# Layer zero's last steps and layer one's first sequence, reordered on all engines

## What was changed

At the end of layer zero: GpSimd and VectorE take the scaling and normalising of the first two sequences a step earlier in the last body, one half of VectorE's `first_branch(1)` in step 5 and the other in step 6; the last low part of the gated output is computed by VectorE (`low_gated`) instead of GpSimd; the first sequence's transpose goes ahead of the last `attend`; TensorE's four filling matmuls are dropped. The biases `bq` and `bk` are loaded at the start of layer zero, and the scaled `bqm` is computed in step 1 of its last body (`query_biases`). In layer one: the first sequence's keys are projected to another PSUM bank than its queries, so `keys` there waits for `queries` no more; sequences 2 to 7 are centred by ScalarE (scale and bias of an activation, with the bias `-mean * rstd` from VectorE's `minus_mean`) instead of GpSimd; several short operations change places; and the second sequence's first scores come before the first one's last transposes.

```diff
         wqkv = ksb("wqkv", [P, CH, QKVR], F32)
+        bq = ksb("bq", [P, CH], F32)
+        bk = ksb("bk", [P, CH], F32)
+        row_i = ksb("row_i", [P, 2], I32)
+        par = ksb("par", [P, 2], F32)
+        bqm = ksb("bqm", [P, 2, CH], F32)
...
+            sp.dma_start(bq[:], bq_d).then_inc(wqkv_in, 16)
+            sp.dma_start(bk[:], bk_d).then_inc(wqkv_in, 16)
             sp.wait_ge(cleared, 16)
...
+                    if last and s == 3:
+                        first_roots(0)
                     if last and s == 4:
-                        first_roots(0)
                         split_qkv(0)
+                        first_add(0)
                     if last and s == 5:
+                        first_roots(1)
                         split_qkv(1)
-                        first_add(0)
                     if last and s == 6:
-                        first_roots(1)
                         first_power()
+                        first_centre()
                     if last and s == 7:
-                        first_centre()
                         first_add(1)
...
+            pool.iota(row_i[:], pattern=[[0, 2]], base=0, channel_multiplier=1).then_inc(rows_numbered, 1)
             steps(0)
...
-            split_gated(STEPS - 1, BODY - 1)
             add_squares(STEPS - 1, BODY - 1)
...
             steps(STEPS // BODY - 1, True)
+            first_high_x(0)
             square(STEPS - 1, BODY - 1)
             high_gated(STEPS - 1, BODY - 1)
-            for b in range(2):
-                first_high_x(b)
+            first_high_x(1)
 
...
+            def low_gated(t, s):
+
+
+                dve.wait_ge(gated_high, t + 1)
+                dve.tensor_tensor(gated_lo[:, s % 2, :], gated[:], gated_hi[:, s % 2, :].bitcast(F32),
+                                  ALU.subtract).then_inc(gated_split, 1)
 
...
-            def first_branch(g):
+            def first_branch(g, t0, t1):
 
                 dve.wait_ge(rms_first_done, g + 1)
-                for m in range(GT * g, GT * g + GT):
+                dve.wait_ge(acc_done, 2 * (STEPS - BODY + 2 * g + 2))
+                for m in range(GT * g + t0, GT * g + t1):
                     last = dve.scalar_tensor_tensor(acc[:, m, :], acc[:, m, :], rms_first[:, m:m + 1], g16[:, m, :],
                                                     ALU.mult, ALU.mult)
-                last.then_inc(branch_first_done, 1)
+                if t1 == GT:
+                    last.then_inc(branch_first_done, 1)
+
+            def query_biases():
+
+
+                dve.wait_ge(rows_numbered, 1)
+                dve.tensor_scalar(row_i[:, 0:2], row_i[:, 0:2], 4, 1, ALU.logical_shift_right, ALU.bitwise_and)\
+                    .then_inc(parity, 1)
+                dve.wait_ge(parity, 1)
+                dve.tensor_scalar(par[:, 1:2], row_i[:, 1:2], 0.25, None, ALU.mult).then_inc(parity, 1)
+                dve.tensor_scalar(par[:, 0:1], row_i[:, 0:1], -0.25, 0.25, ALU.mult, ALU.add).then_inc(parity, 1)
+                dve.wait_ge(wqkv_in, 48)
+                dve.wait_ge(parity, 3)
+                for m in range(2):
+                    dve.tensor_scalar(bqm[:, m, :], bq[:], par[:, m:m + 1], None, ALU.mult)
 
...
                     for j in range(4):
-                        if last and s in (4, 6) and j == 3:
+                        if last and s in (3, 5) and j == 3:
                             dve.wait_ge(scored, 4 * t + 4)
-                            first_squares(s // 2 - 2)
+                            first_squares(s // 2 - 1)
                         decays(t, j, 2 * it + s % 2)
...
                         low_queries(t + 1)
-                    else:
-                        first_branch(1)
+                    if last and s == 6:
+                        first_branch(1, BT, GT)
                     if s >= 2 or not first:
                         accumulate(t - 2, (s - 2) % BODY, 0)
...
+                    if last and s == 1:
+                        query_biases()
+                    if last and s == 3:
+                        first_branch(0, 0, GT)
                     if last and s == 5:
-                        first_branch(0)
-                    if last and s == 6:
                         first_moments()
+                        first_branch(1, 0, BT)
                     if s == BODY - 1 and not last:
...
             steps(STEPS // BODY - 1, True)
+            first_low_x(0)
             gates(STEPS - 1, BODY - 1)
+            accumulate(STEPS - 2, BODY - 2, 0)
+            low_gated(STEPS - 1, BODY - 1)
+            accumulate(STEPS - 2, BODY - 2, 1)
             int8_layer(STEPS // BODY - 1, BODY - 1)
-            for u in range(2):
-                accumulate(STEPS - 2, BODY - 2, u)
-            for b in range(2):
-                first_low_x(b)
+            first_low_x(1)
             for u in range(2):
                 accumulate(STEPS - 1, BODY - 1, u)
...
                         attend(t - 1, (s - 1) % BODY)
-                    scores(t, s // 2 - 2 if last and s in (4, 6) else None)
+                    scores(t, s // 2 - 1 if last and s in (3, 5) else None)
...
                 steps(it)
             steps(STEPS // BODY - 1, True)
+            first_turn_x(0)
             attend(STEPS - 1, BODY - 1)
             for u in range(2):
                 back(STEPS - 2, BODY - 2, PAIRS - 2, u)
-            for b in range(2):
-                first_turn_x(b)
+            first_turn_x(1)
             sum_squares(2 * GT, 3 * GT)
-            fill(4)
             for u in range(2):
                 back(STEPS - 1, BODY - 1, PAIRS - 1, u)
             sum_squares(3 * GT, TILES)
...
+    def key_bank(b):
+
+        return bank[5][:, 0:SEQ] if b == 0 else bank[0][:, SEQ:2 * SEQ]
+
...
         def power(b):
-            pool.wait_ge(var_done, b - 1)
+            pool.wait_ge(var_done, b - 1 + (b > 2))
             pool.tensor_tensor(rstd[:, 2 * b:2 * b + 2], var[:, 2 * b:2 * b + 2], half[:, 0:BT], ALU.pow)\
                 .then_inc(rstd_done, 1)
 
-        def centre(b):
-            pool.wait_ge(rstd_done, b - 1)
-            for i in range(2 * b, 2 * b + BT):
-                pool.tensor_scalar(acc[:, i, :], x[:, i, :], mv[:, i, 0:1], rstd[:, i:i + 1],
-                                   ALU.subtract, ALU.mult).then_inc(xn_done, 1)
-
...
+        power(2)
         roots()
-        power(2)
-        centre(2)
+        power(3)
         pool.memset(chosen[:], 0.0)
         pool.memset(vm[:], 0.0).then_inc(tabled, 1)
-        power(3)
-        centre(3)
         tables()
         pool.wait_ge(tabled, 3)
         spread_values(0)
         for b in range(FIRST, BATCHES):
             add_branch(b)
             power(b)
-            centre(b)
             if b == FIRST + 1:
                 spread_values(1)
...
         def constants():
 
-            dve.wait_ge(consts, 8)
-            dve.memset(one[:], 1.0).then_inc(biases, 1)
-            dve.tensor_scalar(row_i[:, 0:2], row_i[:, 0:2], 4, 1, ALU.logical_shift_right, ALU.bitwise_and)\
-                .then_inc(consts, 1)
-            dve.wait_ge(consts, 9)
-            dve.tensor_scalar(par[:, 1:2], row_i[:, 1:2], 0.25, None, ALU.mult).then_inc(consts, 1)
-            dve.tensor_scalar(par[:, 0:1], row_i[:, 0:1], -0.25, 0.25, ALU.mult, ALU.add).then_inc(consts, 1)
-            dve.tensor_copy(numberf[:], number[:]).then_inc(consts, 1)
-            dve.wait_ge(w_in, 64)
-            dve.wait_ge(consts, 12)
-            for m in range(2):
-                dve.tensor_scalar(bqm[:, m, :], bq[:], par[:, m:m + 1], None, ALU.mult).then_inc(biases, 1)
-            dve.wait_ge(biases, 3)
+            dve.wait_ge(consts, 7)
+            dve.memset(one[:], 1.0)
+            dve.tensor_copy(numberf[:], number[:])
 
...
+        def minus_mean(b):
+            dve.wait_ge(rstd_done, b - 1 + (b > 2))
+            s = slice(2 * b, 2 * b + BT)
+            dve.scalar_tensor_tensor(centre_by[:, s], mv[:, s, 0], -1.0, rstd[:, s], ALU.mult, ALU.mult)\
+                .then_inc(centre_known, 1)
 
...
 
+        moments(2)
         squares()
-        moments(2)
+        queries(0, 0)
         constants()
-        queries(0, 0)
         moments(3)
+        minus_mean(2)
         values(0)
+        layer0_branch(FIRST)
         maxima(0)
         queries(0, 1)
-        layer0_branch(FIRST)
+        minus_mean(3)
         for b in range(BATCHES):
...
                         low_x(p + 1)
+                if b == 0 and 1 <= m <= BATCHES - FIRST:
+                    minus_mean(FIRST + m - 1)
+                if (b, m) == (0, TWOS - 1):
+                    queries(1, 0)
+                    maxima(g + 1)
                 copy_turns(g)
...
-                    if m == later(b)[0] + 1:
+                    if b and m == later(b)[0] + 1:
                         queries(b + 1, 0)
                     if m == later(b)[1] + 1:
...
-                        maxima(k)
+                        if k != TWOS:
```

(91 more changed lines are left out.)

## What the kernel has to compute

```python
def _layernorm(x, axis=-1, eps=1e-05):
    m = jnp.mean(x, axis=axis, keepdims=True)
    v = jnp.var(x, axis=axis, keepdims=True)
    return (x - m) / jnp.sqrt(v + eps)
...
    # layer zero, after the heads: attn is b x s x 2048
    attn = _rmsnorm(attn, norm_w)
    gate = jax.nn.sigmoid(hidden_states @ gate_w.T)
    return gate * attn @ out_w.T
...
    # layer one's attention, 16 heads of 16
    Q = (X @ Wq.T + bq).reshape(B, S, H, d_head) * scale
    K = (X @ Wk.T + bk).reshape(B, S, H, d_head) * scale
    V = (X @ Wv.T + bv).reshape(B, S, H, d_head)
    scores = jnp.einsum('bqhd,bkhd->bhqk', Q, K)
    scores = jnp.where(causal[None, None], scores, -jnp.inf)
    attn = jax.nn.softmax(scores.astype(jnp.float32), axis=-1).astype(X.dtype)
    out = jnp.einsum('bhqk,bkhd->bqhd', attn, V).reshape(B, S, D)
    return out @ Wo.T + bo
...
    x = x + s * g          # layer zero
    xn = _layernorm(x, axis=-1)
    s = _L1_attn_ref(xn, ...)
    g = _silu(_L1_ffn_ref(xn, ...))
    x = x + s * g          # layer one
```

## Baseline

| what | value |
|---|---|
| median of 3 runs | 1052.26 us (1050.74 to 1057.85) |
| the profiled execution | 1056.99 us, span 1055.2 us |
| TensorE matmuls (PE) | 986.5 us busy, 93% of the span |
| VectorE (DVE) | 683.8 us, 65% |
| ScalarE (ACT) | 557.5 us, 53% |
| GpSimd (POOL) | 416.2 us, 39% |
| end of layer zero's last matmuls | 692.94 us |
| first scores of layer one's first sequence | 698.58 us |
| first scores of its second sequence | 747.47 us |

### One profiled run, no edit

How to read it: one execution, slowest core, us unless ns; L and a number is a source line. 1 busy time by engine, 2 the same in 40 slices (tenths; PEclk the granted TensorE clock), 3 DMA queues, 4 the chain that set the end, 5 groups by cost and what they waited for, 6 DMA issues and landing times. The chain is left out here.

```text
span 1055.2 us, 22955 instructions
## 1 busy us (share of the span) xinstructions
PE 986.5 (93%) x7999; PEld 827.8 (78%) x8000; DVE 683.8 (65%) x1598; ACT 557.5 (53%) x1316; POOL 416.2 (39%) x420
## 2 busy tenths in 40 slices
PE   4999999999999999999999999887889899989787
PEld 3888888888888888888888888776666688876564
DVE  6867566656656665664765666766686555568876
ACT  7545455545545544554544555335557745565553
POOL 6424234233323333332432434588346600036651
PEclk9999999999999999999999999978989999999989
DMA  5500100100100100100100000020102235432220
GB/s 209 213 1 1 52 1 2 50 0 0 50 0 0 50 0 0 50 0 0 50 0 0 0 2 1 1 81 1 61 16 81 76 116 160 151 121 81 81 80 21
DMA packets 29036, 49.05 MB, mean 46 GB/s; under 512 B 3293, under 2 KB 23773, under 8 KB 28893
## 3 DMA queue, kind: packets, MB, share of 16 engines
q1 hardware_dynamic: 25899, 39.81, 11.2%
q0 software_dynamic: 3072, 8.39, 2.4%
HBM read 34.43 MB, written 18.87 MB: 51 GB/s over the span
## 5 line engine op out<-in xcount | busy, mean ns | idle before, releaser
L483 POOL TENSOR_TENSOR gated_lo<-gated,gated_hi 128x512 fp32r<-128x512 f32 x64 | 82.8, 1294 | 339.4 <-ACT gated_hi L617 339.4
L713 DVE SCALAR_TENSOR_TENSOR gated<-th,two 128x512 f32<-128x512 f32 x64 | 43.9, 686 | 124.9 <-ACT sq L622 120.5
L723 DVE TENSOR_TENSOR acc<-bank,acc 128x512 f32<-128x512 f32 x128 | 88.0, 688 | 43.1 <-PE bank L1070 43.0
L912 PE MATMUL bank<-xn_hi,w_hi 128*128 128x512 f32 x254 | 106.7, 420 | 0.9 <-ACT q L572 0.9
L693 DVE TENSOR_TENSOR aw<-two,decay 128x256 f32<-128x256 f32 x256 | 105.6, 413 | 1.0 <-PE two L984 1.0
L912 PE MATMUL bank<-xn_lo,w_hi 128*128 128x512 f32 x254 | 100.1, 394 | 0.0
L912 PE MATMUL bank<-xn_hi,w_lo 128*128 128x512 f32 x254 | 99.3, 391 | 0.0
L1003 PE MATMUL two<-aw,v 128*64 128x256 f32 (+1 forms) x1024 | 97.3, 332 | 1.5 <-DVE aw L694 1.5
L700 DVE TENSOR_TENSOR q_lo<-q,q_hi 128x512 fp32r<-128x512 f32 x64 | 52.2, 815 | 65.6 <-ACT q_hi L576 65.5
L1003 PEld LDWEIGHTS two<-aw,v 128*64 128x64 f32 x1024 | 63.4, 136 | 28.8 <-DVE aw L694 1.7
L1717 DVE COPY probT<-two 128x768 f32<-128x768 f32 x64 | 60.8, 949 | 36.6 <-PE two L2232 36.4
(11 more groups left out here) (287 smaller groups left out, 2919.6 us busy)
## 6 DMA issues: line engine op xcount, KB each, us to landing
w_stage<-in_w SPq DMA_DIRECT2D x16, 640.5 KB, 4.9
parts<-xs SPq DMA_DIRECT2D x28, 256.0 KB, 2.2
wqkv<-rows SPq DMA_DIRECT2D x20, 256.0 KB, 2.9
raw<-in_w SPq DMA_DIRECT2D x4, 768.0 KB, 4.6
x<-in_x SPq DMA_DIRECT2D x4, 512.0 KB, 6.0
yg<-parts SPq DMA_DIRECT2D x8, 256.0 KB, 2.7
out<-xo SPq DMA_DIRECT2D x7, 256.0 KB, 2.2
wqkv<-in_wqkv SPq DMA_DIRECT2D x1, 776.0 KB, 9.5
```

The source lines that it names most:

```text
L483: pool.tensor_tensor(gated_lo[:, s % 2, :], gated[:], gated_hi[:, s % 2, :].bitcast(F32), ALU.subtract).then_inc(gated_split, 1)
L723: dve.tensor_tensor(part, out[:], part, ALU.add).then_inc(acc_done, 1)
L912: last = pe.matmul(out, a[:, i, c, cols], b[:, c, toks], start=(c == 0 and a is w_hi and b is xn_hi), stop=(c == CH - 1 and a is w_lo))
```

## On the chip

New time over old: 0.9881, so faster.

The changed kernel takes 1039.91 us in the median (1038.63 to 1045.13, 5 runs) beside 1052.18 us before. The ratio is 0.9881, with a 95% interval of 0.9844 to 0.9919: faster by 1.2%. The profiled execution has a span of 1043.4 us beside 1055.2.

The account below looks back on a forecast made before the run. The prediction took waits between engines, not TensorE's work, to bound the kernel around the change. Its terms, 5 + 2 + 6 + 2 - 1 = 14 us off the median, gave 1038 us, with 1029 to 1047 as the range.

Parts of the forecast that it names:

- The rounds of the first sequence: Layer one, first sequence: freed of GpSimd's centring, seven rounds gain 6 us, part of it clock no longer lost.
- the rounds approach 4.3 us: First sequence of layer one: without GpSimd's centring, rounds come near the quickest one's 4.3 us.
- Layer zero's end: Last output matmuls of layer zero: gated_lo's subtraction on VectorE and an earlier normalisation together gain 5 us.
- on VectorE that subtraction can follow at once: Layer zero's end: gated_lo, moved from GpSimd, directly follows the high part on VectorE; part of the 5 us.
- the normalisation one step earlier: Layer zero's end: normalising earlier takes work out of VectorE's tail; part of the 5 us.
- Layer one's start: First scores of layer one: scaled biases at hand and keys in their own bank start them about 2 us sooner.
- The second sequence's first scores: Layer one, second sequence: its first scores gain 2 us once GpSimd is freed of the centring.
- VectorE's extra work in steps 5 and 6: Layer zero's last body: work moved into these steps may delay TensorE, a loss of 1 us.
- The way to a slower time: Layer zero's tail and first sequence: TensorE's clock stays low without fillers, about 1056 us; chance 0.04 for slower by over 1%.

## Looking back

### Why the prediction was right

The forecast was 1038 us, by 14 us of gains; 1039.91 us was measured. The main cause of the outcome is GpSimd's centring of sequences 2 to 7, which the change gave to ScalarE: put back on GpSimd, the first sequence's rounds take 39.38 us instead of 33.02 and the kernel 1048.34 us; alone on the kernel before, it brings those rounds from 38.97 to 33.01 us and the kernel to 0.9945 of its time.

- **The rounds of the first sequence, 6 us forecast, 5.95 measured.** The mechanism was right: an in-order GpSimd centred for 2.43 us between one sequence's power and the next one's addition, for which VectorE waited, and the rounds 2 to 4 could not be shorter than this loop, 5.84 us, or 7.5 us with the spreading of values. These three rounds took 19.17 to 19.20 us in all four profiled executions with the centring on GpSimd and 15.79 to 15.86 us in all three with it on ScalarE, so 3.3 us are the loop itself; in the kernel before, one of them took 5.84 us at a granted clock of 1.00 and another 5.83 us at 0.50. The other 2.6 us lie in the rounds around it. The kernel before was granted the lower level, 0.50, in its round 0 (5.34 us beside 4.11 in the changed kernel), and the changed kernel 1.00 throughout. The forecast counted part of its 6 us as clock, and that part hangs on the execution: the clock fell in these rounds in all four with the centring on GpSimd, but also in one of the three with it on ScalarE, where it was 0.66 twice and all seven rounds together took 34.98 us. The forecast that the rounds approach 4.3 us was too hopeful in the middle: they took 4.8 to 5.9 us in rounds 1 to 4, as VectorE, 9.86 us busy of 10, sets the pace now.
- **Layer zero's end, 5 us forecast, 4.00 measured, by another way.** The step "on VectorE that subtraction can follow at once" failed. It began at once but took 1.68 us instead of the 0.69 us that VectorE's operations of this shape mostly take, beside GpSimd's sum of squares, and with it put back on GpSimd the end took 7.18 us instead of 7.21. What shortened it is the other half of that term, the normalisation one step earlier: alone on the kernel before it took the end from 11.21 to 7.54 us, since GpSimd's 5.31 us of centring no longer stood ahead of the subtraction, nor VectorE's scaling of the first sequences (2.82 us) ahead of the gated output. Now VectorE's last additions end the layer, 0.63 us behind TensorE's last matmul.
- **Layer one's start, 2 us forecast, 2.55 measured.** Of these, about 1 us is clock: with the five tensors moved alone, and with ScalarE's centring alone, the start was left as before and took 7.66 us instead of 8.62, with the first scores at 0.92 us instead of the 1.65 of the lower level; with the earlier steps alone it took 8.49 us, with the scores at 1.61. That leaves 1.6 us for the early biases and the bank of the keys, argued from those runs and not tried alone.
- **The second sequence's first scores, 2 us forecast, 1.48 measured** (8.97 us before, 7.49 changed); their new place in the order was not tried alone.
- **VectorE's extra work in steps 5 and 6, 1 us forecast as a loss, cost nothing** (119.87 us for steps 51 to 63 beside 119.89). Two effects may cancel here: with the earlier steps alone these steps took 119.33 us, with the tensors moved alone 120.64.
- **What the sum left out: 2.6 us lost in layer zero's unchanged steps.** The five small tensors for the early biases lie ahead of layer zero's tensors and shift them. Moved alone, with no instruction changed, they made steps 0 to 51 take 528.31 us instead of 525.63, and the kernel 1.0029 times as long.
- **The sum came out as close as it did with some luck.** Layer zero's end and the second sequence's scores brought 1.5 us less than forecast; layer one's start brought 0.55 us more, and the loss of 1 us did not come. These cancel, and the 2.6 us that nobody counted are what turned 14 us into the 11.8 between the two profiled executions, and 12.3 between the medians.
- **The way to a slower time** was a clock that stays low without the filling matmuls, at some 2 us a round; round 0 of the kernel before, at 0.50, was 1.2 us longer than the changed kernel's at 1.00. In the changed kernel the clock is 1.00 in every window from 680 to 750 us. Without the fillers it fell to 0.66 there when the centring went back to GpSimd, and to 0.66 and 0.55 when the subtraction of the low part did; with the fillers it fell to 0.50 in the kernel before and stayed at 1.00 from 690 to 740 us with ScalarE's centring alone. So the fillers did not decide it in these executions, and what did is open. Leaving them out was not tried alone.

### What to carry to other kernels

Where an in-order engine stands in a loop with another, add up the loop from the chain of waits (here 2.43 + 1.24 + 1.2 + 0.7 us and the hand-overs): that sum, not the engine's busy share, is the shortest round, and moving its longest piece to an engine with slack is worth the difference down to the next bound. Ask which engine is next: here VectorE was full at once. Price a part by the stretch that it touches: further down, single executions of the same instructions differed by 4 us. And time the allocation alone when a change adds tensors ahead of others; a loss in code that nobody touched is otherwise looked for in the wrong place.

### What the runs showed of the hardware

- The place of operands in SBUF changed the speed of matmuls: 48 bytes a partition, by the shapes of the five tensors, set ahead of layer zero's and nothing else changed, made step 51 8.81 us long instead of 8.73 (563.89 to 572.70 us, before 562.14 to 570.87), with one group of matmuls of 512 columns at 395 instead of 391 ns. Which operand does it, and which places are good, was not tried.
- VectorE's operations with two inputs in SBUF lengthen beside GpSimd: gated_lo took 1.68 us, ending 0.56 us after GpSimd's operation that began 0.14 us before it, and the two branches at 713.50 us took 1.93 us together instead of 0.87 beside GpSimd's addition. The Trainium skill, page "SBUF — State Buffer", section "Who interferes with whom", says that a VectorE instruction with two SBUF inputs contends with a GpSimd instruction that reads SBUF. The trace agrees, with 1.68 us beside 0.69.
- The clock fell in different places in executions with the same instructions there: layer one's first scores took 1.65 us at a granted 0.50 in the kernel before and 0.92 us at 1.00 with the tensors moved, behind the same idle 2.22 us of TensorE. One execution does not tell what such a stretch costs.
